# Value products of a cross-attention taken four chunks at a time, six probability buffers, one weight loaded late

**Trace summary.** The page is one execution under the profiler, slowest core; times in us unless marked ns, Lnnn a source line. Parts: engine busy times, 40 slices in busy tenths (PEclk is TensorE's granted clock), DMA queues, the critical chain, the costliest instruction groups (busy, mean ns, idle before and its releaser), DMA issues.

```text
span 564.1 us, 16245 instructions
## 1 busy us (share of the span) xinstructions
PE 527.6 (94%) x6073; PEld 437.1 (77%) x6073; DVE 384.8 (68%) x761; ACT 329.6 (58%) x468; POOL 316.7 (56%) x275
## 2 busy tenths in 40 slices
PE   7885979999999999999999999999989878799996
PEld 7464847888888888888888888888776556699996
DVE  4963577677777777777777777776753876566754
ACT  1652146776776767666767667776665456443421
POOL 7494167679779787787787787784042052300000
PEclk9997579999999999999999999999998898799999
DMA  8344283648558467376385484583400400000001
GB/s 232 123 94 88 69 183 88 144 97 185 135 119 182 109 128 182 98 156 155 86 181 143 108 182 123 121 186 74 100 1 2 152 2 1 1 2 1 0 2 34
DMA packets 23585, 57.35 MB, mean 102 GB/s; under 512 B 7414, under 2 KB 16631, under 8 KB 23284
## 3 DMA queue, kind: packets, MB, share of 16 engines
q1 hardware_dynamic: 23540, 56.77, 43.2%
HBM read 18.03 MB, written 0.46 MB: 33 GB/s over the span
## 4 chain that ended last, share of the span: by engine, by line
PE 85%; DVE 7%; ACT 4%; issue 2%; DMA 1%; POOL 0%; DVEq 0%; ACTq 0%; POOLq 0%
PE st L497 28%; PE mx L497 20%; PE pv L497 19%; PE ms L497 16%; DVE part_max L1153 1%; PE mx L881 1%; DMA x_sb<-in_x 1%; DVE s_max L1240 1%; DVE s_rel L1246 1%; DVE ffn L1010 0%; DVE stats L1000 0%; DVE ffn L1290 0%; DVE xn L1010 0%; ACT w_hi L1666 0%; ACT x_s L1500 0%
## 5 line engine op out<-in xcount | busy, mean ns | idle before, releaser
L1153 DVE TENSOR_REDUCE part_max<-mx 128x1 f32<-128x500 f32 x329 | 221.2, 678 | 88.6 <-PE mx L497 88.4
L1461 ACT ACTIVATE p<-st 125x896 f32<-125x896 f32 x192 | 176.2, 918 | 85.0 <-PE st L497 82.4
L497 PE MATMUL mx<-k_hi,q_blk 128*128 128x500 f32 x329 | 145.3, 444 | 5.0 <-DVE q_blk L1134 3.6
L497 PEld LDWEIGHTS st<-q_stack,k_stack 97*125 97x125 f32 x768 | 111.4, 189 | 11.1 <-issue 2.9
L497 PE MATMUL st<-q_stack,k_stack 97*125 97x224 f32 x768 | 118.6, 277 | 0.6 <-ACT q_stack L1454 0.6
L497 PE MATMUL pv<-p,v 125*32 125x112 f32 x3072 | 94.7, 263 | 1.4 <-ACT p L1461 1.4
L497 PEld LDWEIGHTS pv<-p,v 125*32 125x32 f32 x3072 | 70.9, 110 | 22.2 <-issue 17.7
L497 PEld LDWEIGHTS mx<-k_hi,q_blk 128*128 128x128 f32 x329 | 63.8, 195 | 22.9 <-DVE part_max L1153 10.6
L1761 POOL TENSOR_TENSOR c_hi<-ctx,ones 128x500 fp32r<-128x500 f32 x39 | 39.8, 1022 | 40.6 <-issue 20.8
L1773 POOL TENSOR_TENSOR k_lo<-k_f,k_hi 128x500 fp32r<-128x500 f32 x48 | 60.4, 1258 | 3.8
L1770 POOL TENSOR_TENSOR k_hi<-k_f,ones 128x500 fp32r<-128x500 f32 x48 | 49.1, 1022 | 7.8 <-POOL k_lo L1773 3.8
(11 more groups left out here) (241 smaller groups left out, 695.6 us busy)
## 6 DMA issues: line engine op xcount, KB each, us to landing
k_stack<-k_hi SPq DMA_DIRECT2D x128, 187.5 KB, 4.7
ctx<-in_ctx_t SPq DMA_DIRECT2D x48, 250.0 KB, 2.7
k_stack<-k_lo SPq DMA_DIRECT2D x64, 187.5 KB, 4.8
w<-in_w SPq DMA_DIRECT2D x1, 2048.0 KB, 8.0
fw<-in_fw SPq DMA_DIRECT2D x1, 1029.0 KB, 12.2
xw<-in_xw SPq DMA_DIRECT2D x1, 516.0 KB, 4.4
mw<-in_mw SPq DMA_DIRECT2D x1, 450.5 KB, 5.0
x_sb<-in_x SPq DMA_DIRECT2D x1, 448.0 KB, 4.5
```

Source lines behind the costliest of these rows:

```text
L497: return pe.matmul(o, lhs, rhs, start=start, stop=stop, skip_group_check=True)
L1153: dv.tensor_reduce(part, scores, AX, ALU.max).then_inc(mx_read, 1)
L1461: ac.activation(split(p_sb[s % PB][:, :]), st[s % 2][0:CK, :, 0:HALF], ACT.Exp) \
```

**Timings so far.**

- median of three runs: 567.49 us (565.91 to 567.58)
- profiled execution: its own time, its span: 565.97 us, 564.1 us
- mean granted TensorE clock: 0.953
- TensorE busy: 527.6 us, 94%
- TensorE weight loads: 437.1 us, 77%
- VectorE busy: 384.8 us, 68%
- ScalarE busy: 329.6 us, 58%
- GpSimd busy: 316.7 us, 56%
- chain that ended last, on TensorE: 85%
- one batch of the attention, 212.86 to 234.91 us: 22.05 us

**Computes.**

```python
# cross-attention, 16 heads of 8; the mask is ones
Q = (q @ wq.T + bq).reshape(b, s, H, DK).transpose(0, 2, 1, 3)
K = (k @ wk.T + bk).reshape(b, -1, H, DK).transpose(0, 2, 1, 3)
V = (v @ wv.T + bv).reshape(b, -1, H, DK).transpose(0, 2, 1, 3)
scores = jnp.einsum('bhqd,bhkd->bhqk', Q, K) / np.sqrt(DK)
scores = jnp.where(mask == 0, jnp.float32(-1e-09), scores)
att = jax.nn.softmax(scores, axis=-1)
x = jnp.einsum('bhqk,bhkd->bhqd', att, V)
...
# mixture of experts
for e in range(E):
    we = jnp.sum(jnp.where(sel == e, rw, 0.0), axis=-1)
    h = jax.nn.silu(xf @ w1[e].T) * (xf @ w3[e].T)
    out = out + h @ w2[e].T * we[:, None]
```

**Patch.** The value products are taken four chunks at a time: at steps 4 and 8 for the chunks before, at step 0 of the next iteration for the last four. The probabilities get six buffers instead of four, so an exponential waits for the value product six chunks back. To make room, the experts' second weight `w2` (1024 KB) leaves the weight tile that is loaded at the start; it gets a tile of its own in the memory that the feed-forward part uses, and its load is issued behind that of the experts' first weights, once the last output product of the attention is done. TensorE waits for it before the first product that reads it.

```diff
-PB = 4
+PB = 6
+VALUE_GROUP = 4
...
-        fw = sb("fw", [128, FW_N])
-        fwq, fwk, fwv, fwo, gate_t, ln1, ln2, w2_t = (fw[:, a:a + n] for a, n in FW.values())
+        fw = sb("fw", [128, FW["w2"][0]])
+        fwq, fwk, fwv, fwo, gate_t, ln1, ln2 = (fw[:, a:a + n] for k, (a, n) in FW.items() if k != "w2")
...
+        w2_t = sb("w2_t", [128, FW["w2"][1]], where=late)
...
-            for part in (slice(0, FW["wo"][0]), slice(FW["gate"][0], FW_N)):
+            for part in (slice(0, FW["wo"][0]), slice(FW["gate"][0], FW["w2"][0])):
...
             sp.dma_start(w13[:, :], w13_d).then_inc(ld_13, 16)
+            sp.dma_start(w2_t[:, :], fw_d[:, FW["w2"][0]:FW_N]).then_inc(ld_f, 16)
...
                     if s == 0 and i.plus(-1).within(B):
-                        for n in (NC - 2, NC - 1):
+                        for n in range(NC - VALUE_GROUP, NC):
                             pv_product(i.plus(-1), n)
-                    elif s > 0 and s % 2 == 0 and i.within(B):
-                        for n in (s - 2, s - 1):
+                    elif s > 0 and s % VALUE_GROUP == 0 and i.within(B):
+                        for n in range(s - VALUE_GROUP, s):
                             pv_product(i, n)
...
                 if m == 0:
+                    pe.wait_ge(ld_f, 48)
                     pe.wait_ge(sig["fo_tok"], NP)
```

**Effect.** The edit cost 2.4% of the run time.

| | before | after |
|---|---|---|
| median | 567.54 us (565.91 to 567.93) | 581.08 us (579.14 to 581.72) |
| ratio of the times | | 1.0238, 95% interval 1.0207 to 1.027 |
| span of the profiled execution | 564.1 us | 579.2 us |
| mean granted TensorE clock | 0.953 | 0.952 |
| one batch | 22.05 us | 22.93 us |

What follows compares the result with a forecast made beforehand. TensorE was taken to bound the 16 attention batches, with VectorE's reads close behind. From 567.5 us, 16 us of saved switches and 26 us of added waits gave 577 us, range 567 to 584.

Steps and rivals of the forecast that it cites:

- The bound: Attention batches: TensorE bounds all 16 at 22.05 us each, with VectorE's 678 ns reads out of two buffers near that bound.
- The rival: Attention batches: VectorE's idle reads catch up during value runs, hardly a wait appears, 551 us; chance of faster 0.15.
- The saving: TensorE's stream: three of six value-product switches per batch removed, 0.3 to 0.36 us each, 48 of them, about 16 us.
- The waits: Where value runs covered VectorE's reads: added waits of 1.75 us in each of 15 batches, 26 us.
- step 2: Next mx product must wait for a VectorE read; with its exposed weight load about 0.35 us a batch.
- steps 6 and 7: mx products wait for VectorE's reads likewise, plus its small reduction: about 0.5 us a batch.
- step 10: Row transposes wait for last read and final maximum, with only the denominator between: about 0.9 us a batch.
- The late load: Second weight's load has 50 us before first use at 493 us, and nothing early waits for it: 0.
- The sum: Whole kernel: 567.5 - 16 + 26 = 577 us, range 567 to 584; chance of slower 0.78.

**Why the prediction was right.**

**The main cause.** Groups of four value products cost TensorE more in waits for VectorE, which reads the products for the row maxima (`mx`) out of two banks, than they save in switches into and out of the value products. With the grouping alone undone, six buffers and the late load kept, the kernel took 567.31 us beside 566.99 us for the kernel before. With VectorE's reads cut from 678 to 192 ns the same grouping turned from 13.5 us slower into 4.9 us faster (556.40 against 561.31 us).

**The bound.** The prediction said that TensorE bounds a batch at 22.05 us and that VectorE's two-buffer reads stand close behind. Right: in its chain of waits a batch before is TensorE's products from end to end. VectorE is busy 14 us a batch with its 21 reads, and what matters is not that sum but whether each gap between two value runs is long enough for the reads in it. During a run of 64 value products VectorE has read both banks and idles, since no product fills them, so it can't work ahead for the gap that follows:

```profile
228.35 1.74 PE L500 MATMUL pv<-p,v 125*32 125x112 f32 x64
...
230.55 1.35 DVE L1157 TENSOR_REDUCE part_max<-mx 128x1 f32<-128x500 f32 x2 [1.42 <-PE mx L500]
```

The rival, that the reads catch up during the runs with hardly a wait and the time falls to 551 us, did not come about: a batch takes 22.93 us.

**The saving.** It was to be 0.3 to 0.36 us for each of 48 merged pairs, about 16 us. Measured 0.32 us: two runs of 0.90 us became one of 1.67 us, and one mx product fell from 0.42 to 0.23 us. 48 x 0.32 = 15.4 us. The Trainium skill, page "TensorEngine Tiling (Array Packing)", section "Key Properties", says that "Changing tiling mode (not just tile) drains the TensorE". The trace fits this: the value products use 32-column tiles and the row maxima's the whole array, and the product behind a run takes 0.19 us more however long the run was (0.42 us behind 32 matmuls and behind 64). That the drain is what takes these 0.19 us is not tested by a run of its own.

**The waits.** A batch has 12 steps, and the value runs of steps 2, 6 and 10 are gone. Forecast in their places: 0.35 us at step 2, 0.5 us at steps 6 and 7, 0.9 us at step 10, where the transposes of the row maxima need the last maximum. Measured from the chain: 0.34, 0.52 and 0.98 us. Each came where a value run used to stand. Taking these last transposes 0.43 us of scores later, all else kept, gave 5.0 us back (576.12 us), so that term too is tested and not only read off; what it does not remove passes to the denominator.

**The late load.** Forecast as 0. The load of `w2` was issued at 459.8 us and landed after 10.6 us; the first product that reads it starts at 508.9 us, 38 us later.

**The sum.** It was 577 us, the measured time is 581.08 us, inside the range. Per batch 0.75 us were forecast and 0.88 us measured, which makes 2 us of the 4. Another 1 us is the gain counted for the last batch, below; about 1 us is left, half of it because the sum was rounded down (567.5 - 16 + 26 is 577.5). The profiled executions differ by more than the medians, 15.1 us: the stretch from the first small reduction of a row maximum to the last is 12.6 us longer (335.6 us before, 348.2 after), the start is 1.6 us later and what follows is 0.9 us longer. The start is not shown to belong to the change, and in the four profiled executions with full reads it goes with the granted clock. From 10 to 20 us that was 0.83 in the profiled execution before and 0.66 in that after, and the first reduction came at 74.2 and 75.8 us. With the grouping alone undone these figures were 0.83 and 74.5 us, with the last transposes moved 0.66 and 75.7 us. The profiled execution before was itself a short one, 565.97 us against a median of 567.54 us.

**What the sum left out.** The prediction counted 48 merges as gain, those of the last attention batch too, where no maxima are read. There the gain is not seen: the first half of the feed-forward part is woven into that batch, and a low clock meets its large products. The first self-attention output starts 40.7 us after the last small reduction instead of 37.4. This belongs to the grouping: it was 40.2 to 40.9 us in all three profiled executions with groups of four and 37.0 to 37.4 us in all three with pairs, reads short or long. Before and after, the four feed-forward products (the lines with `x4`) and 16 score products of the self-attention in the chains of waits:

```profile
426.40 1.72 PE mx L497 x4
...
438.69 2.88 PE st L497 x16
```

```profile
438.67 0.64 ACT ffn_t L1604
439.31 0.14 issue
439.44 3.75 PE mx L500 x4
...
455.43 3.61 PE st L500 x16
```

and the windows in which the clock fell, before and after (time, its length, busy time and instructions of TensorE, its weight loads, VectorE, ScalarE and GpSimd, then the granted clock, the DMA share and GB/s):

```profile
418.00:422.00 4.00, 2.00 (x39) 1.29 (x37) 3.26 (x9) 2.12 (x6) 2.07 (x3) 1.00 0.00 0
422.00:426.00 4.00, 3.73 (x43) 3.20 (x43) 0.21 (x1) 2.48 (x4) 0.00 (x0) 0.57 0.02 4
```

```profile
434.00:438.00 4.00, 2.31 (x31) 1.95 (x28) 2.02 (x6) 2.26 (x5) 0.95 (x1) 1.00 0.00 0
438.00:444.00 6.00, 4.84 (x15) 2.42 (x17) 0.73 (x2) 2.11 (x3) 0.00 (x0) 0.52 0.01 3
```

After, TensorE was busy 2.31 of 4 us, and then was granted 0.52 of 2.4 GHz for the six us in which it had large products to do. Before, it was busy 2.00 of 4 us, and the low stretch (0.57 at 422 to 426 us) met mostly score and value products; the large ones started at 426.40, near its end. The four products make 2.0 us of the 3.3 us and the 16 make 0.7 us. Later waits absorb most of the 3.3 us with full reads, where 0.9 us are left at the end (155.2 us behind the last small reduction instead of 154.3). With short reads 3.1 us are left (155.5 against 152.4). Why less is absorbed there was not tested, and each end is read from one execution.

**What to carry to other kernels.**

A long run on the bounding engine is also cover for the consumers of its other results. Before merging two such runs to save a switch, take each gap that the merge opens and compare the bounding engine's work in it with what the consumer must do in the same gap, at the depth of the buffers between them; average busy shares (68% for VectorE here) hide it. If a merge is wanted, first shorten or move what the gap exposes: here the reads of 678 ns, and the transposes that need the last maximum.

**What the runs showed that was not expected.**

- A product held up by a wait costs more than the wait. In the gap at step 2 the wait itself was 0.08 us, but the product for the row maxima took 0.49 instead of 0.23 us, since its weight load (0.19 us) could start only behind the read that it waited for.
- A half-clock stretch is as costly as the work that falls into it: the same four feed-forward products of 512 columns took 3.75 us at a granted clock near half and 1.72 us when the low stretch had nearly passed.
